# The last stage of image pairs 2 and 3 moved behind the start of the line sweeps, with its butterflies on GpSimd

### Which function is being tuned?

```python
# x: (8, 64, 128, 128) float32; _gn: normalisation over groups of 2 channels of one image
def _L0_conv_ref(x, ...):
    h = concat(haar_dwt(x))                                 # (8, 256, 64, 64)
    h = gelu(batchnorm(conv1x1(h, w_c1)));  res = h         # 64 channels
    o = layernorm_chw(dwconv3x3(h))
    h = conv1x1(gelu(conv1x1(o, w_pw1)), w_pw2) + res
    h = gelu(batchnorm(conv1x1(h, w_c2)))                   # 256 channels: 4 bands; statistics over all images
    return haar_idwt(h[:, :C], h[:, C:2*C], h[:, 2*C:3*C], h[:, 3*C:])

def _sweep(x, K, pad, reverse):                             # K: 9 taps, 64 -> 64 channels
    def step(prev, xi):
        new = xi + relu(conv_along_the_line(prev, K, pad))
        return (new, new)
    ...                                                     # one line after another, 127 steps

def _L1_conv_ref(x, kernel_td, kernel_dt, kernel_lr, kernel_rl):
    y = _sweep(y, kernel_td, ...)                           # down the rows
    y = _sweep(y, kernel_dt, ..., reverse)                  # up
    y = _sweep(y, kernel_lr, ...)                           # along the columns
    y = _sweep(y, kernel_rl, ..., reverse)

x = x + _L0_conv_ref(_gn(x), ...)                           # "x1" below
x = x + _L1_conv_ref(_gn(x), ...)
```

### What was edited?

`head` handles pairs 0 and 1 alone (16 pieces), and the first half of the sweeps is now those two pairs, images 0 to 3. The 16 pieces of pairs 2 and 3 are worked on during the first two sweeps (TD and DT) of the first half, one piece in every group of 16 steps. TensorE puts two blocks of four 64x64 matmuls of 512 columns behind steps 1 and 3 of a group, in banks 4 to 7. ScalarE applies gelu in eight operations on 64 partitions and halves the result in two operations of 128x1024. GpSimd does the whole inverse Haar transform and the addition of x, 12 operations of 128x512. VectorE takes four statistics operations, behind steps of the next group. The second normalisation of these pairs is finished around the LR sweep. TD and DT of the first half are written out step by step on TensorE and ScalarE instead of running as loops. The buffers of the late pieces share space with the buffer that the residual is loaded into, so the residual's loads wait until the second normalisation is done.

```diff
@@ -675,12 +678,13 @@
                                          ACT.Copy).then_inc(zt_ready, 1)
-def head(nc, sem, x, x1s, z, c2, pcol, matrix, bank, gn2_scale, gn2_bias):
-    PIECES = PAIRS * CHUNKS
+def head(nc, sem, x, x1s, z, c2, pcol, matrix, bank, gn2_scale, gn2_bias, affine, epst):
+    NOW = PAIRS // 2
+    PIECES = NOW * CHUNKS
...
-                k, p = u // PAIRS, u % PAIRS
+                k, p = u // NOW, u % NOW
...
-                            sp.dma_start(x1s[dx, :, k * XLINES:(k + 1) * XLINES, bh, p - SRUN + 1:p + 1, :],
+                            sp.dma_start(x1s[dx, :, k * XLINES:(k + 1) * XLINES, 0, 2 * bh:2 * bh + 2, :],
...
-def sweeps(nc, sem, x1s, out, taps, gn2_scale, gn2_bias, bank):
+def sweeps(nc, sem, x, w_c2, mats, x1s, out, taps, gn2_scale, gn2_bias, band_affine, epst, late, bank):
+    GROUP = 16
+    PIECES = STEPS // GROUP + 1
...
+        z = late[:, PAIRS // 2 * PIX2:].rearrange("p (n x) -> p n x", n=PAIRS // 2)
+        xc = part(XROW)
+        x1 = part(XROW)
+        g = part(BANDS * CHUNK).rearrange("p (n x) -> p n x", n=BANDS)
+        both = part(CHUNK)
+        c2 = part(BANDS * P).rearrange("p (n m) -> p n m", n=BANDS)
+        mat = part(3 * P).rearrange("p (n m) -> p n m", n=3)
+        x1_stats = part(2 * PIECES * 4 * BNF).rearrange("p (n f) -> p n f", f=BNF)
...
-            dst = out[2 * p + s].rearrange("c (i a) w -> a c i w", a=2)
+            dst = out[4 * s + 2 * (p % 2) + p // 2].rearrange("c (i a) w -> a c i w", a=2)
...
+            def load_x(u):
+                p, k = PAIRS // 2 + u // PIECES, u % PIECES
+                sp.dma_start(xc, x[p * P:(p + 1) * P, k * XROW:(k + 1) * XROW]).then_inc(xc_in, 16)
+            def store_x1(u):
+                pp, k = u // PIECES, u % PIECES
+                tile = x1.rearrange("p (h a j) -> p a h j", h=XLINES, a=2)
+                for bh in range(2):
+                    for dx in range(2):
+                        sp.dma_start(x1s[dx, :, k * XLINES:(k + 1) * XLINES, 1, 2 * bh + pp, :],
+                                     tile[bh * C:(bh + 1) * C, dx]).then_inc(x1_stored, 16)
             for s in range(HALVES):
                 if s == 0:
-                    for r in range(INFLIGHT):
-                        load_rows(0, r, r, None)
-                    with sp.Fori(0, LOADS // INFLIGHT - 1) as k:
-                        for r in range(INFLIGHT):
-                            load_rows(0, k * INFLIGHT + (INFLIGHT + r), r, k * 16 + 16)
+                    for k in range(LOADS):
+                        load_rows(0, k, k % INFLIGHT, 16 * (k // INFLIGHT) if k >= INFLIGHT else None)
+                        if k == 0:
+                            sp.dma_start(c2, w_c2).then_inc(consts_in, 16)
+                            sp.dma_start(mat[:, 0, :], mats[:, M_GN, :]).then_inc(consts_in, 16)
+                            sp.dma_start(mat[:, 1:3, :], mats[:, M_SEL0:M_SEL1 + 1, :]).then_inc(consts_in, 16)
+                            load_x(0)
+                    for u in range(2 * PIECES):
+                        sp.wait_ge(x1_ready, u + 1)
+                        if u + 1 < 2 * PIECES:
+                            load_x(u + 1)
+                        store_x1(u)
+                    sp.wait_ge(x1_stored, 2 * PIECES * 4 * 16)
+                    sp.wait_ge(gn_done, 1)
...
+            def late_work(u, spot):
+                duo, n = spot // (BANDS + 1), spot % (BANDS + 1)
+                if n == BANDS:
+                    act.wait_ge(g_ready, 2 * BANDS * u + BANDS * (duo + 1))
+                    mine = g[:, 2 * duo:2 * duo + 2, :]
+                    nc.scalar.activation(mine, mine, ACT.Copy, scale=0.5).then_inc(g_halved, 1)
+                    return
+                band, r = 2 * duo + n // 2, n % 2
+                if n == 0:
+                    act.wait_ge(bands_ready, 2 * u + duo + 1)
+                    if duo == 0 and u > 0:
+                        act.wait_ge(g_free, u)
+                place = (band + r) % 2 * C
+                nc.scalar.activation(g[r * C:(r + 1) * C, band, :], bank[4 + 2 * duo + r][place:place + C, :], ACT.Gelu,
+                                     bias=band_affine[place:place + C, 3, band:band + 1],
+                                     scale=band_affine[place:place + C, 2, band:band + 1]).then_inc(g_ready, 1)
             for s in range(HALVES):
-                with act.Fori(0, LOADS // INFLIGHT) as k:
-                    for r in range(INFLIGHT):
-                        act.wait_ge(rows_in[r], k * 16 + 16 * (s * LOADS // INFLIGHT + 1))
-                        rows = y[:, bass.ds(k * (INFLIGHT * LOADROWS * LINE) + r * LOADROWS * LINE, LOADROWS * LINE)]\
-                            .rearrange("p (h b j) -> p b h j", b=HB, j=W2)
-                        for b in range(HB):
-                            last = nc.scalar.activation(rows[:, b], rows[:, b], ACT.Identity,
-                                                        bias=gn2_bias[:, s, b:b + 1],
-                                                        scale=gn2_scale[:, s, b:b + 1])
-                        last.then_inc(rows_ready, LOADROWS)
+                if s == 0:
+                    for k in range(3):
+                        normalise(0, k)
+                    for u in range(PIECES):
+                        for spot in range(2 * BANDS + 2):
+                            late_work(u, spot)
+                        for k in range(3 + 2 * u, min(5 + 2 * u, LOADS)):
+                            normalise(0, k)
...
+                    for n in range(STEPS - 1):
+                        for c in range(CHAINS):
+                            turn(H2 - 1 - (n + 1) // 2, n % 2, n % 2, c, n + (base + 2))
+                            spot = (n % GROUP - 3) * CHAINS + c
+                            if 0 <= spot < 2 * BANDS + 2:
+                                late_work(PIECES + n // GROUP, spot)
...
+            def late_bands(u, duo):
+                pixels = z[:, u // PIECES, u % PIECES * CHUNK:(u % PIECES + 1) * CHUNK]
+                if duo == 0 and u > 0:
+                    pe.wait_ge(g_ready, u * 2 * BANDS)
+                for n in range(2):
+                    for r in range(2):
+                        place, band, half = (n + r) % 2 * C, 2 * duo + n, slice(r * C, (r + 1) * C)
+                        last = nc.tensor.matmul(bank[4 + 2 * duo + r][place:place + C, :],
+                                                c2[half, band, half], pixels[half], start=True, stop=True)
+                last.then_inc(bands_ready, 1)
+            def with_bands(sweep, group):
+                base = sweep * STEPS + 1
+                for j in range(min(GROUP, STEPS - group * GROUP)):
+                    for c in range(CHAINS):
+                        step(sweep, c, j % 2, group * GROUP + (base + j))
+                        if c == 1 and j in (1, 3):
+                            late_bands(sweep * PIECES + group, j // 2)
             for s in range(HALVES):
                 for sweep in range(SWEEPS):
+                    if s == 0 and sweep in (TD, DT):
+                        if sweep == TD:
+                            pe.wait_ge(consts_in, 48)
+                        for group in range(PIECES):
+                            with_bands(sweep, group)
+                        continue
+                    if s == 0 and sweep == LR:
+                        pe.wait_ge(gn_mv, 1)
+                        nc.tensor.matmul(bank[4][:, 0:2], mat[:, 0, :], gn_st[:, 0, :], start=True, stop=True)\
+                            .then_inc(gn_mean, 1)
+                        pe.wait_ge(gn_var, 1)
+                        for bh in range(2):
+                            for n in range(2):
+                                last = nc.tensor.matmul(bank[5][:, 4 * n + 2 * bh:4 * n + 2 * bh + 2], mat[:, 1 + bh, :],
+                                                        gn_st[:, n, :], start=True, stop=True)
+                        last.then_inc(gn_sel, 1)
...
+            def late_stats(number, j):
+                if j == 0:
+                    dve.wait_ge(x1_ready, number + 1)
+                last = nc.vector.bn_stats(x1_stats[:, bass.ds(number * 4 + j, 1), :],
+                                          x1[:, j * CHUNK:(j + 1) * CHUNK])
+                if j == 3:
+                    last.then_inc(stats_ready, 1)
+            def td_group(group, last_group):
+                for j in range(GROUP - 2 if last_group else GROUP):
+                    if j % 2 == 0:
+                        dve.wait_ge(rows_ready, group * GROUP + (j + 3))
+                    for c in range(CHAINS):
+                        r = row(group * GROUP + (j + 1), c)
+                        step(TD, c, j % 2, r, r, group * GROUP + (j + 1))
+                    if j < 4 and not (isinstance(group, int) and group == 0):
+                        late_stats(group - 1 if isinstance(group, int) else group + -1, j)
+            def dt_group(group, last_group):
```

(153 more changed lines are left out.)

47 lines of the change are left out of this document (30 added, 17 removed).

### What did one profiled run look like?

The page is one execution under the profiler, slowest core; times in us unless marked ns, Lnnn a source line. Parts: engine busy times, 40 slices in busy tenths (PEclk is TensorE's granted clock), DMA queues, the critical chain, the costliest instruction groups (busy, mean ns, idle before and its releaser), DMA issues. The chain is left out here.

```text
span 3035.6 us, 60624 instructions
## 1 busy us (share of the span) xinstructions
PE 2701.7 (89%) x22094; PEld 2464.2 (81%) x22094; DVE 1829.2 (60%) x4928; ACT 712.9 (23%) x1585; POOL 436.0 (14%) x297
## 2 busy tenths in 40 slices
PE   4679855528999999999999997999999999999994
PEld 1235422208999999999999997999999999999994
DVE  7698499993444444466666665444444466666665
ACT  2498322216000555300000003300455500000000
POOL 0086377750000000000000500000000000000400
PEclk9789877758999999999999998999999999999997
DMA  8300177779500000000000836740000000000475
GB/s 342 133 1 1 50 214 213 211 195 256 80 0 0 0 0 0 0 0 0 0 0 0 160 61 191 186 65 0 0 0 0 0 0 0 0 0 0 96 125 111
DMA packets 513307, 204.26 MB, mean 67 GB/s; under 512 B 408048, under 2 KB 506608, under 8 KB 506992
## 3 DMA queue, kind: packets, MB, share of 16 engines
q1 hardware_dynamic: 428784, 182.78, 23.0%
q10 hardware_dynamic: 84480, 20.98, 3.2%
HBM read 136.59 MB, written 67.11 MB: 67 GB/s over the span
## 5 line engine op out<-in xcount | busy, mean ns | idle before, releaser
L1096 PE MATMUL bank<-line,taps 128*128 128x128 f32 x20320 | 2274.1, 274 | 33.7 <-DVE line L1131 32.0
L1096 PEld LDWEIGHTS bank<-line,taps 128*128 128x128 f32 x20320 | 2273.3, 191 | 34.4 <-DVE line L1131 32.3
L1119 DVE SCALAR_TENSOR_TENSOR line<-bank,y 128x128 f32<-128x128 f32 x2032 | 675.2, 332 | 1060.4 <-PE bank L1096 1057.2
L1121 DVE SCALAR_TENSOR_TENSOR y<-bank,y 128x128 f32 (+1 forms) x1520 | 565.8, 372 | 0.0
L1064 ACT ACTIVATE y<-fresh 64x128 f32 (+1 forms) x1024 | 325.4, 318 | 681.0 <-DVE fresh L1121 675.0
L966 POOL TENSOR_TENSOR y<-y,res 128x1024 f32<-128x1024 f32 x32 | 76.1, 2429 | 2146.4 <-DVE y L1121 2146.4
L780 PE MATMUL bank<-z,c 128*128 128x512 f32 x256 | 174.5, 848 | 113.3 <-ACT g L808 109.9
L780 PEld LDWEIGHTS bank<-z,c 128*128 128x128 f32 x256 | 67.5, 276 | 219.4 <-ACT g L808 151.2
L1053 ACT ACTIVATE y<-y,gn_bias,gn_scale x128 | 93.6, 802 | 640.3 <-DMA y<-x_rows 639.6
L1121 DVE SCALAR_TENSOR_TENSOR fresh<-bank,y 128x128 f32<-128x128 f32 x512 | 143.7, 281 | 0.0
L808 ACT ACTIVATE g<-bank,bn_affine 128x512 f32<-128x512 f32 x128 | 89.5, 776 | 208.0 <-POOL fly L825 207.7
(11 more groups left out here) (148 smaller groups left out, 880.2 us busy)
## 6 DMA issues: line engine op xcount, KB each, us to landing
xb<-in_x SPq DMA_DIRECT2D x16, 2048.0 KB, 16.3
xc<-in_x SPq DMA_DIRECT2D x32, 1024.0 KB, 5.9
x_rows<-x SPq DMA_DIRECT2D x64, 512.0 KB, 7.6
y<-x_rows SPq DMA_DIRECT2D x32, 1024.0 KB, 8.2
res<-x_rows SPq DMA_DIRECT2D x512, 64.0 KB, 2.7
out<-y ACTq DMA_DIRECT2D x160, 128.0 KB, 4.3
out<-y SPq DMA_DIRECT2D x96, 128.0 KB, 4.3
taps<-in_kern SPq DMA_DIRECT2D x1, 1280.0 KB, 5.5
```

The source lines that it names most:

```text
L1096: last = nc.tensor.matmul(sums(c, sweep, parity), taps[:, sweep * SHIFTS + d, :], line[:, c, :, d:d + W2], start=(d == 0), stop=(d == SHIF ...
L1119: nc.vector.scalar_tensor_tensor(out=inner(line, c), in0=sums(c, sweep, parity), scalar=0.0, in1=src, op0=ALU.max, op1=ALU.add).then_inc(l ...
L1121: nc.vector.scalar_tensor_tensor(out=dst, in0=sums(c, sweep, parity), scalar=0.0, in1=src, op0=ALU.max, op1=ALU.add).then_inc(y_ready[c], 1)
```

### What were the times without the change?

| | before |
|---|---|
| time, median of 3 | 3038.06 us (3036.28 to 3038.9) |
| the profiled execution | 3037.44 us |
| its span | 3035.6 us |
| PE (matmul) busy | 2701.7 us, 89% |
| DVE busy | 1829.2 us, 60% |
| ACT busy | 712.9 us, 23% |
| POOL busy | 436.0 us, 14% |
| mean granted TensorE clock | 0.945 |

### What did the forecast say?

The prediction took VectorE to bound the head and TensorE the sweeps. Its terms, -162 + 40 + 8 + 9 = -105 us, gave 2933 us, range 2905 to 2972 us.

### Faster or slower?

Change in run time: -3.6%.

The changed kernel takes 2927.84 us (median of 4 runs, 2926.91 to 2929.01) against 3037.99 us for the kernel before (median of 4 runs, the three above and one more): 110.2 us less, a ratio of 0.9638 with a 95% interval of 0.9622 to 0.9655. The profiled execution took 2929.01 us, its span is 2927.2 us. The prediction of 2933 us was 5 us too high, inside its range.

A forecast was written before the change was run, and what follows sets the result against it.

The forecast's parts named there:

- TensorE's blocks: In TD and DT: 256 added records in 32 blocks cost 34 us, 40 with loss at entry and exit.
- Sixteen pieces off the head: In the head: 16 of 32 pieces at 10.0 us and 1.8 us of aggregation go, about 162 us less.
- ScalarE's lateness in DT: In DT: eight gelus and two halvings a piece on tight ScalarE stall 1 us a group, 8 us.
- The second normalisation between DT and LR: Between DT and LR: last statistics, their aggregation and small matmuls stand before the chain, about 9 us.
- The other side: In the sweeps: written-out steps or GpSimd slow all 254 steps, 2.23 to about 2.65 us; near 3045 us; slower: chance 0.05.
- The late loads of the residual: In the sweeps: the residual's loads start later but have half a sweep (140 us) before use; no cost added.

### Why was the prediction right?

**Main cause.** Half of a VectorE-bound stage (the 16 pieces of pairs 2 and 3 in `head`, 10 us each) was turned into work beside a TensorE-bound stage (TD and DT, the first two line sweeps), where only TensorE's share of it shows: 38.3 / 16 = 2.4 us a piece. The sweeps began 157.5 us earlier, TD and DT of the first half took 38.3 us more, and the rest of that half 10.3 us more: -108.4 us of span with the small remainders, -110.2 us between the medians. With TensorE's late matmuls left out and all other late work kept, TD and DT took 570.2 us, against 570.4 us before the change, and the kernel 2890.4 us: TensorE's blocks are the whole price in these two sweeps.

**Sixteen pieces off the head, forecast -162 us: right, measured -157.5.** From the end of the batch statistics' computation (344.0 us before, 345.9 after) to the first line of the sweeps it was 350.9 us and is 191.5 us, which is 159.4 less: 1.8 for two aggregations and 9.85 for each piece. The 1.9 us by which the head begins later arise before it, where the diff changes only where z lies in memory. Some 1.3 us of them are TensorE's clock, granted at 0.50 between 336 and 338 us where it was 0.92: the small matmuls ahead of the head run slower. What made the clock fall earlier, and the rest, stay open.

**Why a piece costs 10.0 us there.** VectorE is busy for 199.3 of the 200 us from 360 to 560 us, and part of that is GpSimd: with GpSimd's operations cut to an eighth, VectorE's two-input operations fell from 1.41 and 1.75 us to 0.68 us and the kernel before became 88 us faster, 2.8 us a piece. A third group of two-input operations, beside which GpSimd mostly stands idle, took 0.73 us already before that cut. So the move took the pieces out of a stage in which the two engines slow each other. In the Trainium skill, the "GPSIMD Engine Reference", section 8 (Key points), says that GpSimd shares its SBUF interfaces with VectorE and contends with VectorE instructions that are in a 2-port performance mode or have two SBUF inputs. The trace agrees on the two inputs. Spared are the statistics with one input, 0.68 us with and without GpSimd, and the line updates of the sweeps: with one input in PSUM, they stay at 0.29 and 0.28 us with GpSimd busy 240 us beside them. Not every operation with one input is spared: a copy within SBUF took 1.36 us beside GpSimd and 0.29 us without; no run shows in which mode it was. With GpSimd's late operations cut to an eighth the changed kernel took 2928.1 us, as with them at full width.

**TensorE's blocks, forecast +40 us (34 from the stem's rate and 6 for loss at entry and exit): right in the sum, measured +38.3, but the split was off.** It is 1.20 us for each of 32 blocks of four 64x64 matmuls. The 34 us came from the stem's mean of 1.06 us for eight records, and that mean mixes stretches at full clock (0.87 us for eight) with stretches at lower clock (1.41 us at a granted clock of 0.56). TD and DT run at full clock, so the records themselves are 32 x 0.87 = 27.8 us, and entering and leaving the blocks costs the other 10.5 us, 0.33 us a block. The first part was forecast 6 us too high and the second 4.5 us too low; that they nearly cancelled is luck. Made of 128x128 matmuls, a block costs 1.70 us and the kernel takes 2943.6 us: putting four 64x64 matmuls side by side is worth 15.8 us. The 128x128 block costs nothing beyond its four records of 0.43 us. The Trainium skill's "TensorEngine Tiling (Array Packing)", section "Key Properties", says that changing the tiling mode drains TensorE, which would fit, since each block changes it twice. No run separates this from another loss at the two edges of a block; that the eight records start one after another costs nothing extra within the stem's row.

**ScalarE's lateness in DT, forecast +8 us: wrong, measured 0 to 0.7.** The prediction took ScalarE as tight in DT, where it also moves each finished row, and estimated that eight gelus and two halvings in about five steps would stall the chain for 1 us a group. In the trace ScalarE does fall behind in each group and then moves rows back to back to catch up, but VectorE's line updates keep their distance of 1.12 us on average. In the eight places where the mover is named as the last releaser an update comes at most 0.07 us late, and the next one makes it up. The wait for a moved row comes only when its place is written again, two steps later, and that slack held. In the changed kernel itself DT, where rows are moved, grew by 19.6 us and TD, where none are, by 18.9: the difference leaves 0.7 us for ScalarE. The run without TensorE's blocks shows it by time: with 334 us of ScalarE work in TD and DT, as in the changed kernel, they took what they took before. This is the term that missed, and alone it would make the forecast 8 us too slow. The head gave back 4.5 us less than forecast, which hid about half of that, and the other terms were off by under 2 us each; the forecast of 2933 us came out 5 us too slow.

**The second normalisation between DT and LR, forecast +9 us: right, measured +10.3 from the end of DT to the start of the second half.** TensorE's chain stands still for 9.6 us, 8.75 us longer than before the change. It is a plain serial path: four statistics operations 2.5 us, two aggregations 1.9, and ten small records with VectorE operations between them 3.2, all ahead of the first LR step, and a copy slowed by GpSimd. The remaining 1.6 us, which the prediction does not have, is the clock: after the pause TensorE was granted 0.50 of full speed for its first steps, some 3 us, where it had 1.00 before the change.

**The other side,** that steps written out instead of looped, or GpSimd beside them, slow each of the 254 steps of TD and DT from 2.23 to about 2.65 us, did not occur: without TensorE's blocks the two sweeps took the time of the loops, 570.2 us against 570.4.

**The late loads of the residual,** which the prediction put at nothing, cost nothing that can be seen: the second half's stages differ by +0.6 and -0.1 us.

### What carries over to other kernels?

When work moves from a stage bound by one engine beside a stage bound by another, price it by the second stage's bound alone: here a piece of 10 us on VectorE became 2.4 us of TensorE time, and 128 us of added ScalarE work, 240 us of GpSimd work and 36 us of VectorE work were free. Take the rate of the bound engine from a row at the clock that the second stage has, and look at what entering and leaving costs separately: here 27.8 and 10.5 us. Check the rest against slack, not against busy time: an engine that falls behind for some steps costs nothing as long as its buffers reach over those steps. What is left is the serial tail where the moved work must be finished, paid once: 8.75 us of pause here, and 1.6 us more as TensorE started again at half clock.

### What did the runs show of the hardware?

- Two-input VectorE operations on 128x512 f32 in SBUF took 1.41 to 1.75 us beside GpSimd and 0.68 us without; GpSimd's own took 1.59 to 1.71 us on average in the three groups beside them and 1.27 to 1.29 us beside the sweeps. A VectorE copy within SBUF that met GpSimd took 1.36 us (the copy at 1146.07 us of the changed kernel); with GpSimd's operations cut it took 0.29.
- At full clock a 32-bit record of 512 columns takes 0.43 us in a 128x128 block; eight records of 64x64 in four places took 0.87 us in a row of their kind and 1.20 us between two stretches of 128x128 matmuls.
- After a pause of 9.6 us, broken only by ten small records, TensorE's granted clock was 0.50 for about 3 us and then 1.00; after a pause of 0.86 us at the same place it was 1.00 throughout.
- 2540 128x128 matmuls written out on TensorE ran at the rate of the loop (570.2 against 570.4 us), with the DMA engines at a busy share of 0.33 beside them.
